# Row minima split into a high and a low part ahead of their turn, turned in f32r, and spread to the queries from PSUM

## What was changed

The minima are split before the turn, in token layout: VectorE takes the minimum twice, once rounded to f32r (the high part) and once in f32, negates the high part, and adds the two for the low part: four small operations, the third waiting for the first and the fourth for the third. The 16 columns stand behind 96 columns of zeros, so the turn is two f32r matmuls of 112 x 128 by an identity in f32r instead of two f32 matmuls that wrote to partitions 96 to 111 alone. ScalarE's spread reads PSUM; the copy of the high part on ScalarE and the subtraction on VectorE are gone. The bank of the turn is now given back by the spread. The identity in f32r and the zeros are written once, in the first unit, and one small constant is no longer loaded.

```diff
--- before.py
+++ after.py
...
-JOBS = {'xT': 'dve', 'proj': 'act', 'sumsq': 'act', 'v': 'act', 'vimg': 'act', 'shift': 'dve', 'o': 'dve',
+JOBS = {'xT': 'dve', 'proj': 'act', 'sumsq': 'act', 'v': 'act', 'vimg': 'act', 'shift': 'shift', 'o': 'dve',
...
-        negm = sb("negm", [P, 2, 2, 4 * HPG], F32, o); o += 256
+        negp = sb("negp", [P, 2, 2 * HPG, 2], F32, o); o += 128
+        identr = sb("identr", [P, P], F32R, o); o += 512
...
-        crow = sb("crow", [P, 2, QH], F32R, arena + 43 * KB_)
+        negm = sb("negm", [P, 2, 2, 96 + 4 * HPG], F32R, arena + 43 * KB_)
...
-        emptied_by = {'act': sem("emptied_by_act"), 'dve': sem("emptied_by_dve")}
+        shift_written = sem("shift_written")
+        emptied_by = {'act': sem("emptied_by_act"), 'dve': sem("emptied_by_dve"), 'shift': shift_written}
...
-        shift_high = sem("shift_high")
-        shift_low = sem("shift_low")
-        shift_written = sem("shift_written")
+        negm_order = sem("negm_order")
...
-        n_const, n_rows = 3, 1 + 3 + 4 + 2
+        n_const, n_rows = 2, 1 + 3 + 4 + 2
...
                 ps = open_bank(job_at[('shift', u)])
                 pe.wait_ge(negm_done, u + 1)
                 for qt in range(2):
-                    mm = pe.matmul(ps[96:96 + 4 * HPG, qt * P:(qt + 1) * P], negm[:, u % 2, qt], ident[:, :], start=True, stop=True)
+                    mm = pe.matmul(ps[0:96 + 4 * HPG, qt * P:(qt + 1) * P], negm[:, u % 2, qt], identr[:, :], start=True, stop=True)
                 mm.then_inc(job_done, 1)
...
-            def shift(u):
-                job = job_at[('shift', u)]
-                act.wait_ge(job_done, job + 1)
-                rows_of = slice(96, 96 + 4 * HPG)
-                act.copy(crow[rows_of, 0, :], psum[rows_of, bank_of[job], 0:QH]).then_inc(shift_high, 1)
-
             def spread(u):
                 slot = pair_slot(u, 0)[0]
+                job = job_at[('shift', u)]
                 rows_of = slice(96, 96 + 4 * HPG)
-                act.wait_ge(shift_low, u + 1)
+                act.wait_ge(job_done, job + 1)
                 act.copy(qst[rows_of, slot:slot + 2].rearrange("p a b n -> p (a b) n"),
-                         crow[rows_of, 1, :].rearrange("p (o n) -> p o n", o=1).to_broadcast([4 * HPG, 4, QH])).then_inc(shift_written, 1)
+                         psum[rows_of, bank_of[job], 0:QH].rearrange("p (o n) -> p o n", o=1).to_broadcast([4 * HPG, 4, QH])).then_inc(shift_written, 1)
...
             def maxes(u):
                 dve.wait_ge(max_done, 16 * (u + 1))
-                for qt in range(2):
-                    twice = negt[:, u % 2, qt].rearrange("p (o s) j -> p o j s", o=1).to_broadcast([P, 2, 2 * HPG, 2])
-                    ins = dve.tensor_reduce(negm[:, u % 2, qt].rearrange("p (o j) -> p o j", o=2), twice, AX.X, ALU.min)
-                ins.then_inc(negm_done, 1)
+                if u == 0:
+                    dve.tensor_copy(identr[:, :], ident[:, :])
+                    dve.memset(negm[:].bitcast(F32), 0.0).then_inc(negm_order, 1)
+                    dve.wait_ge(negm_order, 1)
+                high = negm[:, u % 2, :, 96:96 + 2 * HPG]
+                both = negt[:, u % 2].rearrange("p q s j -> p q j s")
+                dve.tensor_reduce(high, both, AX.X, ALU.min).then_inc(negm_order, 1)
+                dve.tensor_reduce(negp[:, :, :, 0], both, AX.X, ALU.min)
+                dve.wait_ge(negm_order, 2 + 2 * u)
+                dve.tensor_reduce(negp[:, :, :, 1], high.rearrange("p q (j o) -> p q j o", o=1), AX.X, ALU.min, negate=True).then_inc(negm_order, 1)
+                dve.wait_ge(negm_order, 3 + 2 * u)
+                with nc.allow_low_precision(reason="the difference of two f32 values is exact here; it is stored as the low part"):
+                    dve.tensor_reduce(negm[:, u % 2, :, 96 + 2 * HPG:96 + 4 * HPG], negp[:], AX.X, ALU.add).then_inc(negm_done, 1)
...
-
-            def shift(u):
-                job = job_at[('shift', u)]
-                if u > 0:
-                    dve.wait_ge(shift_written, u)
-                dve.wait_ge(shift_high, u + 1)
-                rows_of = slice(96, 96 + 4 * HPG)
-                dve.scalar_tensor_tensor(crow[rows_of, 1, :], crow[rows_of, 0, :], lows[rows_of, 0:1],
-                                         psum[rows_of, bank_of[job], 0:QH], ALU.mult, ALU.add).then_inc(emptied_by['dve'], 1)
-                dve.wait_ge(emptied_by['dve'], emptied(job)[1])
-                dve.engine_nop().then_inc(shift_low, 1)
...
-            for dst, src in ((colp[:], T['cols']), (lows[:, :], T['lows']), (ident[:, :], T['ident'])):
+            for dst, src in ((colp[:], T['cols']), (ident[:, :], T['ident'])):
...
-    lows = np.zeros((P, 1), np.float32)
-    lows[96 + 2 * HPG:96 + 4 * HPG] = -1
...
```

More of the change, by code:

```diff
@@ L400, in build @@
         xterms = sb("xterms", [P, 2, 8], F32, o); o += 64
-        lows = sb("lows", [P, 1], F32, o); o += 32
         assert o % 32 == 0
@@ L1179, in _ @@
                      'f_exp': f_exp, 'f_sig': f_sig, 'f_stat2': f_stat2, 'x_stat': x_stat,
-                     'shift': shift, 'spread': spread}
+                     'spread': spread}
             for e in plan:
@@ L1426, in _ @@
             steps = {'consts': consts, 'split': split, 'xstat': xstat, 'xnorm': xnorm, 'xT': xT, 'norm': norm, 'S1': S1, 'maxes': maxes, 'weigh': weigh,
-                     'shift': shift, 'o': o, 'ch_stat': ch_stat, 'ch_ln': ch_ln, 'ch_turn': ch_turn, 'ch_agg': ch_agg,
+                     'o': o, 'ch_stat': ch_stat, 'ch_ln': ch_ln, 'ch_turn': ch_turn, 'ch_agg': ch_agg,
                      'ch_d1': ch_d1, 'ch_sum': ch_sum, 'ch_bc': ch_bc,
@@ L1583 @@
         'd1_b': get('L0_ffn_d1_b'),
-        'ident': eye, 'ind': ind, 'lows': lows, 'sel': np.tile(eye[:32, :32], (4, 1)),
+        'ident': eye, 'ind': ind, 'sel': np.tile(eye[:32, :32], (4, 1)),
     }
```

## The computation

```python
def attention(q, k, v):
    scale = 1.0 / jnp.sqrt(jnp.asarray(HD, q.dtype))
    scores = jnp.einsum('bqhd,bkhd->bhqk', q, k) * scale
    probs = jax.nn.softmax(scores, axis=-1)
    return jnp.einsum('bhqk,bkhd->bqhd', probs, v)
...
img_x = attention(q, k_img, v_img)
txt_x = attention(q, k, v)
out = (txt_x + img_x).reshape(B, L, DIM)
return linear(out, o_w, o_b)
...
x = x + _L0_xattn_ref(_layernorm(x, axis=-1), ctx_2048, ...)
x = x + _L0_ffn_ref(_layernorm(x, axis=-1), ...)
```

## The kernel as it stood

| | |
|---|---|
| median of 3 runs | 564.36 us (559.66 to 565.49) |
| profiled execution | 565.07 us, span 563.2 us |
| mean granted TensorE clock | 0.969 |
| busy share of the span | TensorE 92%, VectorE 64%, ScalarE 55%, GpSimd 41% |
| chain that ended last | TensorE 67%, VectorE 15%, DMA 8%, ScalarE 4%, GpSimd 3%, issue 3% |

### Its profile

One profiled execution on the slowest core, in us unless ns is written; L12 is line 12 of the kernel. 1 busy time (PEld: TensorE's weight loads), 2 busy tenths in 40 slices (PEclk: granted clock), 3 DMA queues, 4 the chain that ended last, 5 costly groups with the idle time before them and its releaser, 6 DMA issues.

```text
span 563.2 us, 9907 instructions
## 1 busy us (share of the span) xinstructions
PE 519.2 (92%) x3800; PEld 318.4 (57%) x3800; DVE 358.9 (64%) x760; ACT 310.3 (55%) x556; POOL 233.5 (41%) x140
## 2 busy tenths in 40 slices
PE   4999999599898999999999999999999999998970
PEld 3888879477664555555556454445454545554430
DVE  4388666667676478567766687384747375439565
ACT  4874367232265466446666364657474646767432
POOL 1230022220075385545546427070716164849531
PEclk9999999889999799999999997999999999999995
DMA  8977379829889969746777685425242363000101
GB/s 297 402 224 275 149 169 259 236 84 309 221 246 278 219 154 245 200 133 174 201 202 199 127 225 162 126 57 127 57 127 58 125 189 118 2 20 19 39 19 56
DMA packets 61328, 91.92 MB, mean 163 GB/s; under 512 B 4513, under 2 KB 29105, under 8 KB 60705
## 3 DMA queue, kind: packets, MB, share of 16 engines
q1 hardware_dynamic: 56848, 74.68, 47.8%
q0 software_dynamic: 3312, 14.51, 7.8%
q10 hardware_dynamic: 1120, 2.10, 1.3%
HBM read 71.87 MB, written 19.66 MB: 163 GB/s over the span
## 4 chain that ended last, share of the span: by engine, by line
PE 67%; DVE 15%; DMA 8%; ACT 4%; POOL 3%; issue 3%; SPq 0%; POOLq 0%; DVEq 0%; ACTq 0%
PE psum L747 12%; PE psum L856 11%; PE psum L820 10%; PE psum L837 9%; PE psum L861 6%; PE psum L895 5%; DMA qscr<-hl 3%; DVE negt L1275 3%; PE psum L932 3%; DVE negt L1273 2%; PE psum L756 2%; PE psum L952 2%; DMA qst<-qscr 2%; PE psum L988 2%; PE psum L884 2%
## 5 line engine op out<-in xcount | busy, mean ns | idle before, releaser
L1090 ACT ACTIVATE prob<-psum 128x512 f32<-128x512 f32 x256 | 138.5, 593 | 99.4 <-PE psum L837 97.2
L1275 DVE TENSOR_REDUCE negt<-psum 128x1 f32<-128x512 f32 (+1 forms) x256 | 134.9, 548 | 55.0 <-PE psum L820 54.7
L1505 POOL TENSOR_TENSOR added<-added,prob 128x1024 f32<-128x1024 f32 x48 | 114.2, 2380 | 14.8 <-ACT prob L1090 9.5
L820 PE MATMUL psum<-kst,qst 96*128 96x512 f32 x256 | 98.9, 462 | 12.8 <-DVE negt L1275 9.2
L1502 POOL TENSOR_TENSOR added<-prob 128x1024 f32<-128x1024 f32 x16 | 38.0, 2372 | 154.6 <-ACT prob L1090 154.6
L837 PE MATMUL psum<-qst,kst 112*128 112x256 f32 x512 | 94.0, 301 | 1.2 <-ACT prob L1090 0.8
L837 PEld LDWEIGHTS psum<-qst,kst 112*128 112x128 f32 x512 | 77.8, 192 | 28.3 <-ACT prob L1090 10.2
L856 PE MATMUL psum<-prob,vring 128*32 128x256 f32 x1152 | 90.7, 397 | 0.0
L820 PEld LDWEIGHTS psum<-kst,qst 96*128 96x128 f32 x256 | 40.7, 190 | 66.9 <-issue 36.8
L1273 DVE TENSOR_REDUCE negt<-psum 128x1 f32<-128x257 f32 x128 | 53.0, 414 | 30.4 <-PE psum L820 30.3
L1455 POOL TENSOR_TENSOR ssum<-sq 128x512 f32<-128x512 f32 x6 | 8.6, 1439 | 80.1 <-ACT sq L1055 63.8
(11 more groups left out here) (159 smaller groups left out, 683.5 us busy)
## 6 DMA issues: line engine op xcount, KB each, us to landing
kst<-kscr SPq DMA_DIRECT2D x96, 256.0 KB, 5.7
vring<-vscr SPq DMA_DIRECT2D x16, 576.0 KB, 7.0
kscr<-hl SPq DMA_DIRECT2D x16, 512.0 KB, 2.9
d<-d POOLq DMA_DIRECT2D x8, 1024.0 KB, 6.9
qst<-qscr SPq DMA_DIRECT2D x48, 128.0 KB, 5.6
vscr<-vbuf SPq DMA_DIRECT2D x18, 256.0 KB, 2.7
qscr<-hl SPq DMA_DIRECT2D x8, 512.0 KB, 5.0
in_c<-ctxT SPq DMA_DIRECT2D x2, 1024.0 KB, 12.4
```

What stands on the lines that cost most here:

```text
L820: pe.matmul(psum[:, n % 3, :], qst[0:96, slot, jj, qt * P:(qt + 1) * P], kst[0:96, slot, jj, half * 512:(half + 1) * 512], start=True, sto ...
L1090: act.activation(prob[:, r % NP, part], score2[:, part], ACT.Exp).then_inc(exp2_done, 1)
L1275: dve.tensor_reduce(negt[:, u % 2, qt, half, HPG + j:HPG + j + 1], psum[:, n % 3, k0:512], AX.X, ALU.max, negate=True)\
L1505: pool.tensor_tensor(added[:, :], added[:, :], prob[:, r % NP, :], ALU.add).then_inc(added_done, 1)
```

## Forecast, written ahead of the run

TensorE was taken as the bound: 0.35 us gained per unit against 0.32 us of wait, about three units gaining, two single costs of about 0.8 us, a sum within 1 us of zero; 565 us, range 559.5 to 570.5.

## Timing with the edit

The kernel now needs 0.64% more time.

| | before | changed |
|---|---|---|
| median of 20 runs each, same chip | 561.58 us | 565.75 us |
| ratio, 95% interval | | 1.0064, 1.0037 to 1.0091 |
| profiled execution | 565.07 us, span 563.2 us | 569.02 us, span 567.1 us |
| mean granted TensorE clock of that execution | 0.969 | 0.964 |

The changed kernel is slower by 0.64%, about 3.6 us. The ratios and means of this document leave out runs over 1.5% above a kernel's fastest, on the second chip 8 of 29 of the kernel before and none of the changed kernel's 12; with those the mean clock of the kernel before is 0.974 there instead of 0.976, and differences of clock to it shrink by up to 0.002.

What follows compares the result with a forecast made beforehand.

Steps and rivals of the forecast that it cites:

- the sum: Prediction's total of TensorE gains, waits for the minima and two single costs: within 1 us of zero.
- The turn in f32r: TensorE's turn per unit: 0.28 us instead of 0.53, 0.10 us less behind it; 5.6 us in 16 units at most.
- The rival that an f32r matmul of 128 columns might be no faster than in f32: TensorE's turn keeps 0.53 us, the 0.32 us wait comes on top: 569.5 us; slower by over 1% had chance 0.2.
- The wait for the minima: In front of each turn, TensorE waits 0.32 us more for three dependent small operations in a row.
- Three units or so with reserve: Units whose minima are ready early enough: gain about 0.35 us each, while most units break even.
- The two single costs: First unit's setting up and one output projection's wait for the spread: about 0.8 us each, estimated.
- The setting up in the first unit: Writing the identity and the zeros in the first unit costs about 0.8 us, estimated.
- The other 0.8 us: One output projection waits for ScalarE's spread instead of VectorE's subtraction: about 0.8 us, estimated.

## Looking back

### Why the prediction was right in its time and wrong in its account

The forecast was 565 us and a change within 1%; measured were 565.75 us and +0.64%. That the two times lie within 0.8 us is in part luck: the forecast started from a median of 3 runs, 564.36 us, and put almost nothing on top, while over 20 runs the kernel before took 561.58 us and the change added about 3.6. The mechanism that it costed came out nearly as costed, and it missed what makes the difference.

**Main cause.** The added time is granted clock, not work. Run again on a second chip, where the ratio was 1.0097, the changed kernel and the kernel before have equal spans times granted clock, below called the time at full clock, within the errors (547.2 and 546.7 us), while the mean clock fell from 0.9758 to 0.9642 and the part of the span lost to it rose from 13.6 to 20.3 us. On the first chip the changed kernel's time at full clock is about the same, 546.3 us. The two traces show where it falls: behind an output projection TensorE was busy for 1.82 of 2.75 us instead of 2.15, waited 0.90 us for the minima instead of 0.57, and then ran from 250.2 to 253.6 us at 1.2 GHz instead of 2.4. That stretch and a second one, behind the next pair of projections, account for 2.6 of the 3.9 us between the traces. The Trainium skill, page "TensorE: Matmul & The Clock Gate", section "A second HAM failure mode: psum-queue depth-cycling", reports of another kernel that frequent short idle moments of TensorE between groups of matmuls made its clock swing between its two levels and cost throughput; the trace agrees, 1.00 ahead of that stretch and 0.50 in it.

**It is the waiting in front of the turn, in good part.** With three idle-time matmuls put ahead of the wait, work that nobody reads, the changed kernel became faster: ratio to the kernel before 1.0049 instead of 1.0097, clock 0.9698 instead of 0.9642, with nothing gained at full clock beyond the error. With the wait added to the kernel before, f32 turn and all, its clock fell from 0.9751 to 0.9685 and it took 1.1% more. The ten traces of all the kernels, two turns in each, show the place: behind the first and the second pair of output projections the clock fell from 1.00 to 0.50 within 1.5 us of the start of the turn in 6 of 8 cases where TensorE had waited 0.90 to 0.92 us for the minima, and in 1 of 12 where it had waited 0.57 us or less. With the identity and the zeros of the first unit written earlier by GpSimd the filling again made the kernel faster, 564.2 against 566.9 us, but its clock rose by only 0.0024 there, with an error of 0.0017. What is left of the loss, about 0.006 of clock with the wait filled, is not settled. Filled with f32 matmuls of the old turn's form it is 0.003, which fits a turn that keeps TensorE busy for less time, but the difference of the two fillings is 0.0022 with an error of 0.0016, too little to tell them apart. A kernel that forms and turns the high part alone, and whose turns wait 2.3 us in all instead of 7.6, also stayed at 0.9702, in four runs. One lead is untested: between 140 and 153 us, in the first unit, six of the eight traces with an f32r turn have a half-clock stretch, neither trace with the f32 turn has one, and in no run was the wait there filled.

**The step that failed: the sum held no term for the clock.** It added TensorE's times as if each microsecond of waiting cost itself alone, and came within 1 us of zero. At full clock that is what was measured, 0.4 us with an error of 0.6. The lower clock alone cost 6.7 us of the span on the second chip (20.3 less 13.6), 5.8 us with every run of the kernel before counted.

**The turn in f32r: right.** Forecast was 0.28 us in place of 0.53 and 0.10 us less behind it, 0.35 in all. Measured were 0.22 us and 0.05 us less behind it, 0.36 in all. With the wait gone (only the high part formed) the step is 0.45 us shorter than before, 1.46 against 1.91, as the turn, with one reduction ahead of it in place of two, also starts 0.09 us earlier. The rival that an f32r matmul of 128 columns might be no faster than in f32 falls by the 0.22 us. The Trainium skill, page "FP8 and Floating Point Precision", section "TensorE Precision Notes", gives a true f32 matmul four passes through the array; the trace agrees in the direction, 0.53 us for two f32 matmuls of 128 columns against 0.22 us in f32r, with the weight load in both.

**The wait for the minima: right.** Forecast was 0.32 us more; the four operations end 0.34 us later (0.62 against 0.28 us), and leaving three of them out shortened the step by 0.42 us. Gain and wait cancel: 1.88 us for the step against 1.91. Three units or so with reserve were to gain 0.35 us each; two in which TensorE did not wait gained 0.45 and 0.64 us (2.35 to 1.90 and 3.27 to 2.63), both in part at half clock before and after.

**The two single costs: one right, one wrong.** The setting up in the first unit was put at 0.8 us. TensorE's turn there starts 2.13 us after the scores instead of 1.06, the kernel fell 0.63 us further behind across that unit, and with the setting up done early on GpSimd 0.6 to 1.0 us came back at full clock, with errors of 0.6 and 0.5. The other 0.8 us, an output projection waiting for the spread, did not occur: in the trace no output projection waits for the spread, and the first one (L894) starts 0.57 us behind the weighted sums ahead of it, as the next matmuls do in any step without a wait. Waits of this kind came when the turn was moved one step later: 4.7 us in five units, which ate what the later turn had gained.

### What to carry to other kernels

Where TensorE is the bound, a wait in its stream can cost more than its own length: look at the granted clock by stretch and at how busy the engine was before each fall, and compare span times clock before one looks for work that was added. A change that shortens an operation of TensorE and lengthens what must be ready ahead of it is judged by the start of that operation: here 0.45 us of gain per unit were there to be had with one operation on the minima, and 0.42 us went into the three small operations behind it. The cheapest of the experiments, dummy matmuls in the wait, showed that the wait cost more than its length: work was added and the time fell.

### What the runs showed of the hardware that was not expected

The clock differs from run to run of one kernel, and the time with it: the changed kernel took 561.3 us at a mean clock of 0.979 and 569.0 us at 0.964. More work in a wait of TensorE shortened the kernel by 4.1 us on the mean (569.3 to 565.3). And three dependent VectorE operations of 0.17 to 0.19 us each follow one another at 0.21 to 0.22 us (205.02, 205.24, 205.45): the handover adds only some 0.03 to 0.04 us.
